# Four-layer graph network on one core: a chunk's new states are finished behind group 3 of the next chunk instead of group 1

### Which function is being tuned?

```python
def _sage_conv(x, src, dst, Wl, Wr, b, n_nodes):
    msgs = x[src]
    summed = segment_sum(msgs, dst, n_nodes)
    cnt = segment_sum(ones, dst, n_nodes)
    agg = summed / maximum(cnt, 1.0)[:, None]
    return agg @ Wl + x @ Wr + b
# block 1: h = relu(layernorm(x)); three _sage_conv (relu after the first two); x = x + h
# block 2: h = relu(layernorm(x)); feat_n = h * rsqrt(out_deg)
#          copy_sum  = segment_sum(feat_n[src], dst)
#          inner_sum = segment_sum(feat_n[src] * feat_n[dst], dst)
#          x = x + (copy_sum @ weight1 + inner_sum @ weight2) * rsqrt(in_deg)
# block 3: h = relu(layernorm(x)); GATv2, elu, GATv2; x = x + ...
```

### What does the change do?

The place where the finishing of chunk i-1 is put into the work on chunk i is moved from behind group 1 to behind group 3, on VectorE (`between`) and on ScalarE. ScalarE's square root goes from step 1 to step 3, and the four parts of normalization from steps 2 to 5 to steps 4 to 7 (a chunk has nine steps, 0 to 8, on ScalarE, the last two with no group to copy); the signal `s_done` moves from step 5 to step 7. SyncE's program, the buffers and the amount of work stay as they are.

```diff
         SUM_LAG = 2
+        FINISH_AT = 3
...
                         operands(k, i, b, g).then_inc(s_ready, 1)
-                        if g == 1 and between:
+                        if g == FINISH_AT and between:
                             between()
...
                 def normed_before(i, b, g):
-                    if g == 1:
+                    if g == FINISH_AT:
                         deviations(i, 0, C)
-                    if 2 <= g < 6:
-                        if g == 2:
+                    if 1 <= g - FINISH_AT <= 4:
+                        if g == FINISH_AT + 1:
                             act.wait_ge(s_scales, normed_at + i)
-                        last = normal_rows(b, (g - 2) * (C // 4), C // 4)
-                        if g == 5:
+                        last = normal_rows(b, (g - FINISH_AT - 1) * (C // 4), C // 4)
+                        if g == FINISH_AT + 4:
                             last.then_inc(s_done, 1)
```

### What did one profiled run look like?

The page is one execution under the profiler, slowest core; times in us unless marked ns, Lnnn a source line. Parts: engine busy times, 40 slices in busy tenths (PEclk is TensorE's granted clock), DMA queues, the critical chain, the costliest instruction groups (busy, mean ns, idle before and its releaser), DMA issues. The chain is left out here.

```text
span 5787.0 us, 73805 instructions
## 1 busy us (share of the span) xinstructions
PE 3709.5 (64%) x19719; PEld 2514.4 (43%) x19719; DVE 3909.2 (68%) x14049; ACT 2746.9 (47%) x6856; POOL 3902.0 (67%) x4002
## 2 busy tenths in 40 slices
PE   5997888888178878886776555467758756560000
PEld 3554555555155555554554344446546523330000
DVE  8997999999444444444554566566669877787553
ACT  5996677777311111112565576522226677780000
POOL 7777777777677767776775777477730077745777
PEclk9999999999555555565566566577778978885555
DMA  2212444332133333334554445433226768862221
GB/s 55 55 48 84 138 158 160 128 116 97 59 95 102 102 92 108 102 96 129 153 161 154 126 143 157 138 102 97 90 93 250 275 119 136 134 135 110 96 95 50
DMA packets 414875, 685.45 MB, mean 118 GB/s; under 512 B 283647, under 2 KB 290054, under 8 KB 409220
## 3 DMA queue, kind: packets, MB, share of 16 engines
q1 hardware_dynamic: 281038, 550.53, 26.9%
q0 software_dynamic: 129216, 130.96, 13.5%
q10 hardware_dynamic: 4342, 0.79, 0.1%
HBM read 310.94 MB, written 373.78 MB: 118 GB/s over the span
## 5 line engine op out<-in xcount | busy, mean ns | idle before, releaser
L792 POOL DMA_INDIRECT G<-states,srcq x1568 | 1510.5, 963 | 490.1 <-issue 476.9
L2295 ACT COPY AT<-PS 128x512 f32<-128x512 f32 (+1 forms) x494 | 285.3, 583 | 1332.6 <-PE PS L1964 783.6
L1472 DVE SCALAR_TENSOR_TENSOR R<-R,same,G 128x64 f32<-128x64 f32 x1568 | 447.7, 285 | 632.1 <-DMA G<-states,srcq 516.8
L1949 PE MATMUL PS<-ident,HH 128*128 128x128 f32 x1964 | 437.7, 368 | 520.7 <-DVE HH L1379 282.9
L1949 PEld LDWEIGHTS PS<-ident,HH 128*128 128x128 f32 x1964 | 315.7, 193 | 634.3 <-DVE HH L1379 313.2
L1964 PEld LDWEIGHTS PS<-WD,AT 128*128 128x128 f32 x2358 | 476.5, 300 | 170.5 <-issue 170.2
L870 POOL DMA_INDIRECT out_nodes<-O,dstq x392 | 395.4, 1009 | 226.5 <-issue 121.2
L1964 PE MATMUL PS<-WD,AT 128*128 128x64 f32 x2358 | 529.6, 398 | 0.0
L792 POOL DMA_INDIRECT EE<-node_info,srcq x392 | 391.2, 998 | 128.5 <-issue 128.5
L792 POOL DMA_INDIRECT PG<-in_x,rs_dst x392 | 390.4, 996 | 119.5 <-issue 119.5
L792 POOL DMA_INDIRECT PG<-in_x,rs_src x392 | 374.8, 956 | 132.7 <-issue 132.7
(11 more groups left out here) (477 smaller groups left out, 10048.5 us busy)
## 6 DMA issues: line engine op xcount, KB each, us to landing
states<-O SPq DMA_DIRECT2D x70, 896.0 KB, 3.6
HH<-states SPq DMA_DIRECT2D x56, 896.0 KB
total<-R SPq DMA_DIRECT2D x56, 896.0 KB, 3.6
XB<-resid SPq DMA_DIRECT2D x42, 896.0 KB
states<-HH SPq DMA_DIRECT2D x28, 896.0 KB, 3.7
G<-states,srcq POOLq DMA_INDIRECT x1568
resid<-XB SPq DMA_DIRECT2D x28, 896.0 KB, 7.0
xl_of_src<-O SPq DMA_DIRECT2D x14, 1792.0 KB, 6.8
```

The costliest lines, as they stand in the source:

```text
L792: return pool.indirect_dma_start(to, None, table_, bass.IndirectOffsetOnAxis(ap=idx, axis=0)).then_inc(signal, 16)
L1472: row = dve.scalar_tensor_tensor(out=R[:, b, j * D:(j + 1) * D], in0=row_before, scalar=same[:, bass.ds(i * C + j, 1)], in1=G[:, b, j * D: ...
L1949: last = pe.transpose(PS[:, 4 + k, q * P:(q + 1) * P], HH[:, b, (g * G4 + q) * D2:(g * G4 + q + 1) * D2], ident[:])
L2295: act.copy(AT[:, k, 0:n * P], PS[:, 4 + k, 0:n * P]).then_inc(s_copied, 1)
```

### What were the times without the change?

| what | value |
|---|---|
| median of three runs | 5766.99 us |
| profiled execution, its own time / its span | 5788.9 us / 5787.0 us |
| TensorE busy | 3709.5 us (64%) |
| VectorE busy | 3909.2 us (68%) |
| ScalarE busy | 2746.9 us (47%) |
| GpSimd busy | 3902.0 us (67%) |
| granted TensorE clock, mean | 0.732 |

### What was expected?

Gathers were taken to bound the third layer, a loop through the load of HH the fourth. Terms of 3, 29 and 5 us made 37 us on paper, taken as 31: 5798 us, range 5772 to 5820.

### Did it help?

New time over old: 1.0083, so slower.

The kernel takes 5812.19 us (median of seven runs, 5795.95 to 5821.94) against 5766.99 us before on the same chip (seven runs): ratio 1.0083, 95% interval 1.0065 to 1.0101, slower by about 48 us (37 to 58) by the ratio and by 45 us by the medians.

A forecast was written before the change was run, and what follows sets the result against it.

The forecast's parts named there:

- The third layer is paced by the gathers; about 3 us at its end: Third layer: gathers set the pace, late finishing uses VectorE's slack; about 3 us where the last chunk's states await a signal.
- The loop of the fourth layer grows by about 2.6 us, 11 times: Fourth layer: HH load issued 6.7 us later, 4.8 us comes back, stores and node rows add; 29 us in all.
- What was to come back: Fourth layer's loop: steps 2 and 3 carry no normalizing any more, which returns 2 x 2.42 = 4.8 us per turn.
- The last chunk adds about 5 us: Fourth layer's last chunk: its closing work waits for a signal two steps later, about 5 us.
- Some of it will be hidden, so 31 us instead of 37: Whole kernel: VectorE no longer holds up groups 2 and 3 and node work moves, so 31 us, not 37.
- The way to the other side: Fourth layer: VectorE and TensorE run ahead, load quicker, about 1.5 us less per chunk, 5750 us; chance of faster 0.07.

### Why was the prediction right, and where its sizes were off?

Forecast were 5798 us, 31 us more than before; measured were 5812.19 us, 45 us more. The main cause is the one that was forecast. In the fourth layer the signal of the finished states now comes 6 to 8 us behind the copy of the last group (the store that waits for it is issued at 3711.42, the copy having ended at 3705.26, and in an earlier chunk at 3425.55 against 3418.06), where it used to come just ahead of the end of that copy (3583.08 against 3583.52). SyncE, whose program waits for that signal before it issues the load of the next right half of HH, issues the load that much later. ScalarE stands still for it: 116.6 us over 11 chunks, against 63.6 us before, and the chunk period rose from 37.5 to 41.2 us. Two runs show it from both sides. With the whole change in place and only the load put ahead of the wait, the wait was gone, the period was 35.4 us and the kernel took 0.9994 times as long as before (0.9979 to 1.0008). The same reordering without the change took only 0.8 us off the period of 37.5 us, so most of what it gives back is what the change had cost. With nothing of the change but the signal, carried by one row normalized two steps later, the kernel took 1.0057 times as long (1.0039 to 1.0075), with a period of 40.9 us.

The Trainium skill, "DMA: Bandwidth & Descriptors", section "Anatomy of one DMA — SWDGE (gpsimd) path", says of the DMA engines in general that they do not wait on semaphores, and that any such wait takes place on the issuing sequencer ahead of dispatch. The trace agrees: in the kernel after, each of the 11 loads was issued 0.85 to 0.87 us behind the first of the two stores that the signal released (3426.42 - 3425.55 = 0.87 in one of them), never ahead of them. The Trainium skill, "Perfetto Trace Analysis", section "DMA Instruction — HWDGE (DVE, Sync)", says that the profiler's row of such a DMA is the issue and not the movement of data; here too the trace agrees, with a row of 0.80 us for a load that ScalarE could use 10.6 us after its issue.

Point by point:

- **The third layer is paced by the gathers; about 3 us at its end.** The mechanism held, the size did not. From its first gather to the end of its last the layer took the same time before and after (496.7 and 496.0 us). It grew by 8.8 us in the changed kernel and by 6.0 us with the change there alone, behind the last gather; two more kernels that leave the third layer as it was differ from each other by 4 us there. The closing sum of the last chunk needs the signal of the chunk before. Before, that signal was given in time and the sum waited for a put: it began 9.6 us after the last row sums were stored (3143.53 to 3153.14). Now it begins 17.1 us after (3144.33 to 3161.47), with ScalarE's normalization named as what it waited for. The timelines of before and after:

```profile
3143.53 0.32 SPq L604 DMA_DIRECT2D total<-R  x1
...
3153.14 1.77 DVE L1204 TENSOR_TENSOR XB<-XB,O 128x256 f32<-128x256 f32 x5 [9.18 <-ACT O L2306]
```

```profile
3144.33 0.32 SPq L605 DMA_DIRECT2D total<-R  x1
...
3158.96 2.43 ACT L2387 ACTIVATE O<-XB,PG 128x64 f32<-128x64 f32 x7
...
3161.47 1.76 DVE L1205 TENSOR_TENSOR XB<-XB,O 128x256 f32<-128x256 f32 x5 [16.71 <-ACT O L2387]
```

- **The loop of the fourth layer grows by about 2.6 us, 11 times.** This is the term that was mis-sized most: it grew by 3.7 us, (453.45 - 412.97) / 11, which is 40.5 us and not 29. The loop, split at the moment when VectorE resumes, the issue of the load and the scaling that waits for it, in means over the same chunks of both kernels (each figure rounded by itself):

| | VectorE resumes to issue | issue to scaling | scaling to VectorE's next | sum |
|---|---|---|---|---|
| before, first six periods | -1.3 us | 9.3 us | 30.3 us | 38.2 us |
| after, first six periods | 7.0 us | 10.4 us | 25.3 us | 42.8 us |
| before, last five | -1.0 us | 10.2 us | 27.5 us | 36.7 us |
| after, last five | 5.7 us | 10.5 us | 23.3 us | 39.4 us |

  What was to come back, 4.8 us of normalization that no longer stands behind the load, came back nearly whole: 4.9 us in the first six and 4.2 us in the last five. In the last five the issue moved by 6.6 us, against 7.2 us forecast (6.7 to the signal, 0.5 for the two stores), with a load 0.3 us slower, and the loop grew by 2.7 us, against 2.4 forecast for a chunk without node rows. What was mis-sized are the first six, with 4.5 us each. There the issue moved by 8.3 us, mostly because 1.45 us of node rows now lie ahead of the signal, and the load itself took 1.1 us longer, a term that the forecast had at nothing; it had set aside 0.2 us per chunk, in the mean of all 11, for node rows. Why the load took longer there was not tested. The trace shows only that before, in these chunks, the two stores had been issued 1.8 and 1.4 us ahead of it (3432.20 and 3432.58, the load at 3433.99), while now all three are issued within 0.9 us.

- **The last chunk adds about 5 us.** From VectorE's resuming on the last chunk to the next stage it was 66.9 us before (3693.56 to 3760.48) and 70.7 us after (3744.78 to 3815.45), 3.8 us more.

- **Some of it will be hidden, so 31 us instead of 37.** This step failed. Taking 6 us off for hiding made the forecast worse: the two layers together grew by 53 us in the profiles, and the kernel by 45 to 48 us in the timed runs, so more than the 37 us on paper arrived. ScalarE stands still while the load is under way and TensorE waits for ScalarE's copies (106.6 us over the 11 chunks), and what VectorE does early only waits longer (90.5 us for the square root, against 19.0 before).

- **The way to the other side**, groups 2 and 3 running ahead and the loop shrinking to the gathers' pace, did not occur as the change stands, because the load was not quicker at its new place: 10.4 us from issue to scaling in the mean, against 9.7. It did occur once the load was issued ahead of the wait: 35.4 us per chunk. What the fourth layer gained there (566.0 to 550.8 us) the third gave back in part, at its end (557.4 us against 550.4).

### What carries over to other kernels?

When a piece of work is moved later, look for what its completion signal releases, and then for what stands behind that wait in the program of the engine that waits: an unrelated load queued behind it moves too. Issue first what the next turn depends on and wait afterwards, and judge both orders where the load's own latency, here about 10 us, lies in the loop. Delay and gain need not weigh the same: making this load usable 3.6 us later cost 3.3 us per chunk, and making it usable 4.1 us sooner gave 0.8 us, as another path was close behind. A period read from one chunk should be checked on another one that carries different side work.

### What did the runs show that had not been expected?

- The place of a load among stores of the same size changes when it lands. In the kernel before, putting the load in front of the two stores hardly moved its issue, but ScalarE could use it 5.6 us after the issue and not 9.7 us after (means of 11 chunks), and its wait fell from 63.6 to 16.6 us over 11 chunks. The kernel took 0.9979 times as long (0.9965 to 0.9992). That the three transfers compete is read from the order alone; it was not tested apart.
- Finishing late is good for the fourth layer once the load does not stand behind the signal. Of the two kernels that issue the load first, the one that finishes behind group 3 took 550.8 us for that layer and the one that finishes behind group 1 took 557.4 us. The first loses more than that in the third layer (557.4 against 547.4 us), so as whole kernels they took 5796.55 and 5791.79 us. The late place in the fourth layer alone, with the load first there, was not run.
- The stage that holds the second attention layer (4620.33 to 5254.04 us before), untouched by any of the kernels, took 633.7 us in the kernel before, 597.3 in the changed one, 643.4 with the change in the third layer alone, 646.6 with the whole change and the load first, 657.0 with the load first alone and 648.9 with the late signal alone. That is more than the whole effect of the change, so one profile of each kernel would have told little about the total. Most of the difference shows in one wait, that of VectorE for the rows of in_x that are loaded there: 97.3, 61.6, 113.6, 112.6, 122.6 and 117.3 us in the same order. Without it the stage takes 530 to 536 us in all six. What makes this wait vary was not tested.
